# A graph-network stack on one core: second propagation step and last layers restaged

## The edit

The second step and `stage_finish` become one stage: the layernorm of h + Z is worked tile by tile inside the search loop (mean from the accumulated sum of the last addition, square on ScalarE, the rest on GpSimd), the relu and its product with the layer-1 weight follow behind the last attention. Half of the transposed input of the step is loaded at the end of the step before. The starting products of a tile (`begin_y`, `values`) are done together, and the first two pairs are searched between them; both probes of a pair are done in one round of the loop. `stage_layer1` and `stage_near` become `stage_tail`, one block: x2 and x3 are no longer stored and read back, three groups are gathered ahead, and the sum over neighbours uses fp32 transposes that accumulate.

```diff
 # stage_first, sync
+                for c in range(2):
+                    ...
+                    sp.dma_start(m.xt[:, 4 * c:4 * c + 4]..., m.turned[XA1, 4 * c:4 * c + 4]...).then_inc(xt_loaded, 16)
 # stage_second, tensor
-                for t in range(4):
-                    logits_of(t)
-                    values(2 * t)
-                    values(2 * t + 1)
-                for t in range(8, T):
-                    values(t)
-                for t in range(T):
-                    begin_y(t)
-                logits_of(4)
-                logits_of(5)
+                for t in range(T):
+                    if t < 4:
+                        logits_of(t)
+                    if t == 5:
+                        logits_of(4)
+                    if t == 8:
+                        logits_of(5)
+                    begin_y(t)
+                    values(t)
...
+                for i in range(T + 1):
+                    if i < T:
+                        turn_h2(i)
+                    if i:
+                        support(i - 1)
 # stage_second, scalar: the loop
-                    probe(p + 1, 0 if p == 1 else 1)
+                    if p > 1:
+                        square(l)
+                        square(l + 1)
+                    probe(p + 1, 0, 0)
+                    probe(p + 1, 0, 1)
+                    if p > 1:
+                        norm(l)
+                        norm(l + 1)
                     if q < T:
                         sel.exponential(act, q)
+                    probe(p + 1, 1, 0)
+                    probe(p + 1, 1, 1)
+                    if q < T:
                         sel.exponential(act, q + 1)
-                    if p == 1:
-                        probe(2, 1)
-                    if p:
-                        probe(p + 2, 0)
 # stage_second, gpsimd: the loop
+                    if p > 1:
+                        center(two(l))
+                        shift_x(l)
+                        shift_x(l + 1)
+                        spread(two(l))
                     sel.newton(pool, p + 1, 0)
+                    if p > 1:
+                        dress(l)
+                        dress(l + 1)
                     sel.newton(pool, p + 1, 1)
                     sel.leave_room(pool, p + 1)
 # stage_second, vector, ahead of the loop: the search of pair 0 between the values
+                sel.cut_below(dve, 0)
+                values(8)
+                sel.gather_top(dve, 0)
+                values(9)
+                sel.gather_top(dve, 1)
...
-def stage_finish(nc, m, a, x_view):
...
-def stage_layer1(nc, m, a):
+def stage_tail(nc, m, a, out_view):
...
-                gather(pool, m, 0)
+                for g in range(3):
+                    gather(pool, m, g)
...
-                                last = pe.matmul(ps_h[:, b, c * P:(c + 1) * P], near[:, g % NEAR_BUFS, b, k, c * P:(c + 1) * P], m.ident32[:, :],
-                                                 start=k == 0, stop=k == K - 1)
+                                last = pe.matmul(ps_h[:, b, c * P:(c + 1) * P], near[:, g % NEAR_BUFS, b, k, c * P:(c + 1) * P], m.ident32[:, :],
+                                                 start=k == 0, stop=k == K - 1, is_transpose=True)
```

More of the change, by code:

```diff
@@ L1166, in sort_top, with sort_rounds @@
         dve.tensor_tensor(self.prefix[:, :, 0], self.m.check[:, 0, self.s, pair], v["goal"], ALU.subtract)
-        for r in range(self.M // 8):
+    def sort_rounds(self, dve, first, last):
+        for r in range(first, last):
             eight = slice(8 * r, 8 * r + 8)
@@ L1558, in stage_first @@
         row_sum = sb("row_sum", [P, 2, 2])
-        e, et = sb("e", [P, 4, N]), sb("et", [P, 2, 2, T, P], F16)
+        e = m.room[:, 0:4 * N].rearrange("p (i n) -> p i n", i=4)
+        et = m.room[:, 6 * N:8 * N].bitcast(F16).rearrange("p (b a j n) -> p b a j n", b=2, a=2, j=T)
         hu = sb("hu", [P, 2, D])
@@ L1966, in _ @@
+                sp.wait_ge(a_ready, T)
+                for i in range(4, 8):
+                    load_x1(i)
+                sp.wait_ge(x1_stored, 16 * direct)
+                sp.wait_ge(late_panel, 32)
             @block.tensor
@@ L2062, in rows, with turn_h2, support @@
                         last.then_inc(r_ready, 1)
+                def turn_h2(i):
+                    if i == 0:
+                        pe.wait_ge(e_low, 4 * T)
+                    pe.wait_ge(h2_low, i + 1)
+                    wait(pe, turn_read, i - 1)
+                    transposes(pe, m, turn_bank(i).bitcast(F16), split[:, i % 4]).then_inc(turn_ready, 1)
+                def support(i):
+                    if i == 0:
+                        pe.wait_ge(w_loaded, 32)
+                    pe.wait_ge(turn_read, i + 1)
+                    wait(pe, s_low, i - 1)
+                    pairs = [((turned[:, i % 2, 0, c], turned[:, i % 2, 1, c]), (w_late[0][:, c], w_late[1][:, c])) for c in range(DC)]
+                    product(pe, s_bank(i), pairs).then_inc(s_ready, 1)
                 queries(0)
@@ L2139, in probe @@
                     act.wait_ge(sel.aimed, 2 * p + k + 1)
[L2140 to L2148, removed]
+                    source, bias = e[:, (2 * p + b) % 6], sel.val["neg_t"][:, p % 3, b:b + 1]
@@ new lines, in relu @@
+                def relu(i):
+                    if i < T:
+                        act.wait_ge(scale_made, i + 1)
+                        wait(act, h2_low, i - 1)
+                        if i == 0:
+                            act.wait_ge(sel.cut, T)
+                        act.activation(h2[:, i % 2], x1_at(m, order[i]), ACT.Relu, bias=shift[:, i:i + 1], scale=scale[:, i:i + 1]).then_inc(h2_made, 1)
+                        act.wait_ge(h2_made, i + 1)
+                        wait(act, turn_ready, i - 3)
+                        act.copy(split[:, i % 4, 0], h2[:, i % 2]).then_inc(h2_high, 1)
@@ L2172, in _ @@
-                probe(1, 0)
-                for t in range(T):
+                probe(0, 1, 0)
+                begin_y(5)
+                values(5)
+                probe(0, 1, 1)
+                sel.exponential(act, 4)
+                begin_y(6)
+                values(6)
+                probe(1, 0, 0)
+                begin_y(7)
+                values(7)
+                probe(1, 0, 1)
+                sel.exponential(act, 5)
+                for t in (8, 9):
+                    begin_y(t)
+                    values(t)
@@ L2193, in _, with step @@
+                for i in range(T + 1):
+                    if i < T:
+                        turn_copy(i)
+                        relu(i + 4)
+                    if i == 0:
+                        square(T - 1)
+                    if i == 1:
+                        norm(T - 1)
+                    if i:
+                        high_s(i - 1)
             @block.gpsimd
             def _(pool):
+                steps = Tally()
+                two = lambda t: slice(t, t + 2)
+                def step(operation):
+                    operation.then_inc(ln_step, 1)
+                    pool.wait_ge(ln_step, steps.next())
@@ new lines, in center, with spread @@
+                def center(s):
+                    pool.wait_ge(a_added, s.stop)
+                    pool.tensor_scalar(ln_mean[:, s], ln_total[:, s], -1.0 / (D * SX), None, ALU.mult).then_inc(centered, s.stop - s.start)
+                def spread(s):
+                    n = s.stop - s.start
+                    pool.wait_ge(squared, s.stop)
+                    step(pool.tensor_scalar(ln_root[:, s], ln_square[:, s], 1.0 / D, EPS, ALU.mult, ALU.add))
+                    step(pool.tensor_tensor(ln_root[:, s], ln_root[:, s], m.minus_half[:, :].broadcast_to([P, n]), ALU.pow))
+                    step(pool.tensor_scalar(ln_scale[:, s], ln_root[:, s], 1.0 / SX, None, ALU.mult))
+                    pool.tensor_tensor(ln_shift[:, s], ln_root[:, s], ln_mean[:, s], ALU.mult).then_inc(scaled, n)
@@ new lines, in shift_x, with dress @@
+                def shift_x(t):
+                    if t == 0:
+                        pool.wait_ge(vectors_loaded, 32)
+                    pool.wait_ge(x_loaded[t % 2], 16 * (t // 2 + 1))
+                    step(pool.tensor_tensor(x[:, t % 2], x[:, t % 2], beta, ALU.add))
+                def dress(t):
+                    pool.wait_ge(normed, t + 1)
+                    step(pool.tensor_tensor(y[:, t % 4], y[:, t % 4], gamma, ALU.mult))
+                    pool.tensor_tensor(x1_at(m, t) if t >= direct else y[:, t % 4], y[:, t % 4], x[:, t % 2], ALU.add).then_inc(x1_made, 1)
@@ L2206, in _ @@
                         sel.guess(pool, p + 2)
+                center(two(T - 4))
+                shift_x(T - 4)
+                shift_x(T - 3)
+                roots(0, 4)
+                spread(two(T - 4))
+                dress(T - 4)
+                dress(T - 3)
+                low_h2(0)
+                low_h2(1)
+                roots(4, 2)
+                low_h2(2)
+                low_h2(3)
```

(154 more changed lines are left out.)

844 lines of the change are left out of this document (352 added, 492 removed).

## What the kernel has to compute

```python
# layer 0, two steps s = 0, 1 (Xf = Xa = h at the start)
logits = (Xa @ W1) @ W2 @ (Xa @ W3).T
A  = softmax over the largest logits of each row that hold 90% of its probability
Xf = R @ Xf                      # R: adj + I, rows divided by their sums
Xa = A @ Xa
Z += Xf @ U1[s] + Xa @ U2[s]
x1 = x + layernorm(h + Z) * gamma + beta
# layer 1
x2 = x1 + adj @ (relu(layernorm(x1)) @ weight) + bias
# layer 2: attention over listed pairs, aggregated; layer 3: graph attention, 16 heads
x3  = x2 + layer2(relu(layernorm(x2)))
seq = relu(layernorm(x3)) @ W_seq
out = x3 + elu(softmax(leaky(s1 + s2) + (1 - adj) * -65500) @ seq @ W_out + b_out)
```

## Baseline

| | us |
|---|---|
| median of the runs | 1730.4 |
| the profiled execution, its own time | 1733.82 |
| span of the profiled execution | 1732.0 |
| TensorE busy (matmuls) | 1453.3 (84%) |
| VectorE busy | 1159.6 (67%) |
| ScalarE busy | 644.7 (37%) |
| GpSimd busy | 576.3 (33%) |
| second step, TensorE stretch | about 640 to 1237 |
| `stage_finish` | about 1240 to 1355 |
| `stage_layer1` | about 1355 to 1590 |
| `stage_near` | about 1600 to 1732 |
| VectorE busy between 1620 and 1700 | 66.5 of 80 |

### Profiler output for the unedited kernel

How to read it: one execution, slowest core, us unless ns; L and a number is a source line. 1 busy time by engine, 2 the same in 40 slices (tenths; PEclk the granted TensorE clock), 3 DMA queues, 4 the chain that set the end, 5 groups by cost and what they waited for, 6 DMA issues and landing times. The chain is left out here.

```text
span 1732.0 us, 22552 instructions
## 1 busy us (share of the span) xinstructions
PE 1453.3 (84%) x7547; PEld 724.1 (42%) x7547; DVE 1159.6 (67%) x3041; ACT 644.7 (37%) x916; POOL 576.3 (33%) x1286
## 2 busy tenths in 40 slices
PE   5887769999999968887669999999545799996596
PEld 3543235444455433333324444444222344443364
DVE  4664688888889515555748988993166367667594
ACT  4643424434343215626265445511044222222132
POOL 2322413322233001604434543500077332221771
PEclk9999879999999989998879999999869999998798
DMA  4754444355433061140111111221331255451662
GB/s 167 266 184 145 158 170 163 120 174 176 146 135 110 25 250 55 61 146 25 37 37 63 47 43 68 74 73 49 113 118 61 83 180 185 174 201 65 199 221 75
DMA packets 67552, 209.79 MB, mean 121 GB/s; under 512 B 8418, under 2 KB 8418, under 8 KB 54372
## 3 DMA queue, kind: packets, MB, share of 16 engines
q1 hardware_dynamic: 53316, 176.28, 29.5%
q10 hardware_dynamic: 10272, 19.01, 2.9%
q0 software_dynamic: 3840, 12.98, 2.6%
HBM read 146.25 MB, written 62.00 MB: 120 GB/s over the span
## 5 line engine op out<-in xcount | busy, mean ns | idle before, releaser
L1133 DVE TENSOR_REDUCE p_table<-p_logits 128x1 f32<-128x2048 f32 x32 | 73.2, 2286 | 79.8 <-PE p_logits L2015 69.7
L1152 DVE MAX8 p_cand<-p_below 128x8 f32<-128x64 f32 (+1 forms) x832 | 121.6, 225 | 2.9
L986 POOL TENSOR_SCALAR p_table<-p_table 128x2 f32<-128x2 f32 x16 | 8.0, 502 | 313.6 <-ACT p_e L963 229.7
L171 PE MATMUL l_o<-sup,late_panel 128*128 128x512 f16 x256 | 97.0, 379 | 1.7 <-PEq L2323 1.7
L171 PE MATMUL p_out_a<-xa,p_et 128*128 128x512 f16 x256 | 97.0, 379 | 1.6 <-ACT p_a L1719 1.6
L171 PE MATMUL p_out_r<-p_xb,p_panel 128*128 128x512 f16 x256 | 97.8, 382 | 0.0
L172 PE MATMUL p_out_r<-p_xb,p_panel 128*128 128x512 f16 x256 | 97.8, 382 | 0.0
L173 PE MATMUL p_out_r<-p_xb,p_panel 128*128 128x512 f16 x256 | 97.6, 381 | 0.0
L171 PE MATMUL p_out_r<-xv,panel 128*128 128x512 f16 x256 | 97.4, 380 | 0.0
L172 PE MATMUL p_out_r<-xv,panel 128*128 128x512 f16 x256 | 97.3, 380 | 0.0
L173 PE MATMUL p_out_r<-xv,panel 128*128 128x512 f16 x256 | 97.1, 379 | 0.0
(11 more groups left out here) (398 smaller groups left out, 3828.1 us busy)
## 6 DMA issues: line engine op xcount, KB each, us to landing
raw_panel<-in_adj_panels SPq DMA_DIRECT2D x16, 1024.0 KB, 6.5
first_row<-in_adj SPq DMA_DIRECT2D x16, 1024.0 KB, 6.8
panels<-panel SPq DMA_DIRECT2D x16, 1024.0 KB, 9.1
p_panel<-panels SPq DMA_DIRECT2D x16, 1024.0 KB, 4.9
late_panel<-panels SPq DMA_DIRECT2D x16, 1024.0 KB, 5.2
n_adj_row<-in_adj SPq DMA_DIRECT2D x8, 1024.0 KB, 5.8
y<-p_u SPq DMA_DIRECT2D x32, 256.0 KB, 2.0
near<-in_adj SPq DMA_DIRECT2D x8, 1024.0 KB, 8.1
```

The costliest lines, as they stand in the source:

```text
L171: pe.matmul(out, ah, bh, start=start and i == 0, stop=False)
L986: pool.tensor_scalar(v["goal"], v["total"], P_TOP, None, ALU.mult)
L1133: dve.tensor_reduce(self.val["row_max"][:, par, b:b + 1], self.ps_l[:, :], AX.X, ALU.max)
L1152: dve.max(self.cand[:, b, g], self.below[:, b, g * self.width:min(N, (g + 1) * self.width)])
```

## Expected

The prediction took TensorE to bound the kernel wherever its operands are there, so gains come from its waits or removed work. Terms of 53, 40, 17 and 8 us sum to 118 us: 1612 us, between 1565 and 1660.

## On the chip

New time over old: 0.898, so faster.

The kernel after takes 1556.12 us (four runs, 1555.6 to 1557.02), the kernel before, run beside it, 1731.46 us: a ratio of 0.898, 95% interval 0.896 to 0.901, or 175 us less. The profiled execution took 1557.02 us, with a span of 1554.8 us.

A forecast was written before the change was run, and what follows sets the result against it.

The forecast's parts named there:

- From the last attention to layer 1: Between second step and layer 1: TensorE's 68.4 us wait for GpSimd's split shrinks to about 15 us; 53 us gained.
- The start and the search loop: Second step's start: early half-input load and two pairs searched between starting products close about 40 of some 60 us idle.
- The neighbour sums: Last stage: transposes halve the records, 23 us of 46.4 go, but VectorE becomes the limit, so about 17 us gained.
- The joint to the last stage: Between layer 1 and last stage: store, gather and weights chain stays, a stage start goes; 8 us gained.
- The layernorm in the loop: Search loop: squares and norms on ScalarE, about 10 us per pair on GpSimd, off TensorE's path if search keeps lead.
- The strongest way to a slower kernel: Search loop: both probes in one round cut 18 us late, seven rounds: 126 us, ending 1738 us; slower chance 0.05.

## Review

### Why the kernel became faster by more than was forecast

The forecast was 118 us less, 1612 us; measured were 175 us less, 1556 us, below the range of 1565 to 1660. The main cause is the one forecast, TensorE no longer waiting: from the end of the first step to layer 1 its waits fell from 150 to 18 us. With them went 27 us more, which the forecast did not count, as the same products ran at a higher granted clock (TensorE's busy time there 601.9 us before, 575.2 after). That makes 159 of the 177 us between the two profiled spans. So the mechanism was right, and two terms of the sum were too small, by 25 and 42 us; one was too large.

**From the last attention to layer 1: forecast -53, measured -78 us.** The step that failed took the 68.4 us that TensorE waited for GpSimd's split of the normalised rows, left 15 us of waiting, and put the clock at nothing. Of waiting 5 us are left, in three rows of 2.6, 2.1 and 0.3. And a wait cost more than its length: behind the first wait of 27 us the granted clock was 0.50, the lower of its two levels (1.2 GHz), and over the rest of the stage before it was 0.85 on average, so that the 320 transposes and products kept TensorE busy for 62.4 us. The same number takes 49.1 us at a clock of 1.00 after. A product of 512 columns there took 0.63 us at the low level and 0.38 us at the high one (2.4 GHz).

The runs divide the term, taken in this order. With the first layernorm left out of the stage before, the stretch fell from 132.5 to 99.3 us. With VectorE also working the low parts of products behind the next tile's scale, and not ahead of it, it fell to 84.9 us. The kernel after takes 70.6 us there when the statistics of its second layernorm are worked only behind the last attention, and 54.1 us with them worked ahead, as it has them. So the move of the first layernorm explains 33 us, the order of VectorE's queue some 14, the lead of the second layernorm 16. The step from 84.9 to 70.6 us, between two different kernels, was not taken apart: the reload of y and x at a stage start is in it.

**The start and the search loop: forecast -40, measured -82 us (9.7 up to the first product of the second step, 29.6 in its starting products, 43.1 in the loop).** The step that failed read idle time from a few slices of 20 us, took it for some 60 us in all, and let 40 of it close. TensorE's waits from the last product of the first step to the last attention add up to 80 us, and after the change to 13 us. The rest came back through the clock, 0.91 before and 0.96 after in the starting products, 0.96 and 1.00 in the loop.

The largest wait, 28.2 us, I put down to the late search at the start. It was an order in a queue: ScalarE stood for 26.5 us at a probe (the pass that tests a row against a threshold) of the pair after next, whose threshold GpSimd had not aimed yet, while the split that TensorE needed lay behind it in ScalarE's queue. With ScalarE's order alone changed, the kernel before takes 1687.6 us, 44 us less: a quarter of the whole gain, 36.5 us of it in the loop. The early search of the first pair counts too: with VectorE's search of it moved behind the starting values the kernel after takes 1596.4 us, 40 us more, as one wait grows from 2.4 to 40.3 us. The early load of half of the input was not tried alone; the 12.5 us that TensorE waited for that load are gone, and a wait of 3.9 us at a stage boundary stands there now.

**The neighbour sums: forecast -17 us, measured none that the runs resolve.** With identity products put back the kernel after takes 1556.8 us, against 1556.1. The records halved (384 to 192), but TensorE's busy time there fell from 46.4 to 29.1 us and not by the 23 us forecast, at a lower clock in the stage (0.92, before 0.96). The step that failed named VectorE as the next limit and looked no further. GpSimd issues the 48 gathers in 77 to 78 us in the kernel before, in the kernel after and with identity products, and in the kernel before it waited 4.0 us at the stage start and 0.2 us for another engine's work between the first and the last. VectorE is nearly full too after the change (18.9 of 20 us). The stretch of the last stage became 9.2 us shorter, about half of that without the transposes, and at most 4.9 us with them.

**The joint to the last stage: forecast -8, measured -6.6 us.** This held: the chain of store, gather and weights stayed, and a stage start went. It had lain between the first gather and the first sum, with 4.0 us of GpSimd's time waiting at it; from that gather to that sum it was 20.0 us and is 15.4. The other 2.0 us lie ahead of the first gather. No run took the joint apart.

**The layernorm in the loop, forecast as free, was free.** GpSimd is busy 228 us of the loop's 400 (before 150 of 443), ScalarE 214 (before 185), and TensorE waits 1.8 us in the whole loop.

**The strongest way to a slower kernel** was two probes in one round making each cut late by 18 us. It was the reverse: in the kernel before that order took the one late hand-over away, and in the loop of the kernel after TensorE waits for no cut.

### What to carry to other kernels

Price idle time from the list of waits, not from busy shares of slices, and add what the clock loses around each hole. Where an engine waits long for another that shows idle time itself, read the other's queue in order: here a probe that could not run yet stood ahead of a split that could (44 us), and a low part ahead of a scale (some 11 us), and only the order had to change. Before shortening work on the busiest engine, look for one that hardly waits for others in that stretch: here GpSimd with its gathers, 77 to 78 us in all three kernels.

### What the runs showed of the hardware

A small VectorE operation took as long as the GpSimd pair beside it. Timelines of the kernel before, VectorE and then GpSimd:

```profile
1655.75 0.27 DVE L2872 TENSOR_REDUCE z_peak<-z_score 128x32 f32<-128x96 f32 x1
1656.09 2.64 DVE L2874 TENSOR_TENSOR z_score<-z_score,z_peak 128x96 f32<-128x96 f32 x1
```

```profile
1656.33 2.27 POOL L2789 TENSOR_TENSOR z_turned<-z_hidden,z_turned 128x512 f16<-128x512 f32 x2
```

A subtraction of 96 columns took 2.64 us and ended 0.13 us after GpSimd's pair of subtractions; a like reduction just ahead of it took 0.27 us. In the kernel after, the loss falls on the 512-column products: their median is 685 ns, as before (684), and single ones take up to 3160 ns (before 3153). Six of their eight groups of six take 6.2 us, where an undisturbed group takes 3.7; before, one did. That is why their busy time rose from 34.3 to 45.5 us while less was lost elsewhere: VectorE as a whole is about as busy there (72.3 of 99.2 us before, 75.9 of 90.0 after). The Trainium skill, page "SBUF — State Buffer", section "SBUF: two separate sides", has VectorE and GpSimd share a pair of ports that the operation which starts first takes for its whole length, two-source VectorE operations among those that can be blocked by a GpSimd one that reads SBUF. These rows agree in the length of the loss. They do not settle the order, since VectorE's subtraction starts 0.24 us ahead of GpSimd's pair in them; no run here separates the port from another cause.

An fp32 identity product leaves two records and an accumulating fp32 transpose one, at the same pace: 48 records in 5.52 us (0.115 us each) against 12 in 1.47 us (0.12 us each). The granted clock from the first neighbour sum to the last product is 0.98 with identity products and 0.92 with transposes, between which TensorE waits for rows. Whether the gaps or the kind of operation let the clock fall, and whether it cost time, was not tried.

GpSimd's gathers of 128 rows take 0.95 us each at the median, with 0.30 us before the next in the timeline, about 1.25 us from one to the next where nothing else stands between them.
